# A fused attention and feed-forward kernel: ones matmuls at the start, the first pair sent by batch, the weights on another queue

### What does this kernel compute?

```python
def attn(hidden, ssm, Wq, Wk, Wv, Wsk, Wsv, Wo):       # hidden = layernorm(x), ssm = ctx_2048
    q = heads(concat([ssm, hidden], -1) @ Wq, 32)      # 32 query heads of 8
    k, v = heads(hidden @ Wk, 8), heads(hidden @ Wv, 8)
    ssm_k, ssm_v = heads(ssm @ Wsk, 8), heads(ssm @ Wsv, 8)
    kcat, vcat = concat([rep(ssm_k), rep(k)], 2), concat([rep(ssm_v), rep(v)], 2)
    # scores + alibi bias; window of 64 keys for ssm, of 32 for hidden; softmax over both
    return softmax(masked(q @ kcat.T / sqrt(8) + alibi)) @ vcat @ Wo

x = x + attn(layernorm(x), ctx_2048, ...)
# feed-forward: both weights rounded to {-1, 0, 1} with one scale each, activations to int8 steps per row
x = x + bitlinear(gelu(bitlinear(layernorm(x), w1)), w2)
```

### What was edited?

Six things. (1) TensorE multiplies a tile of ones by itself 40 times before its first wait for inputs. (2) The first pair's pieces are sent batch by batch: all of batch 0, then all of batch 1, each issue with half the bytes; the first batch's scores wait for `half_moved` alone, the second's for the whole pair. (3) The loads of `w1` and `w2` go from SyncE's queue to ScalarE's, behind `half_moved`; the second slot's tables go to ScalarE's queue too. (4) The squares, the sum, the scaling, clamping, rounding and transposing of the weights come later in the streams. (5) The second pair's rests of q and k, its repeated keys and its turned v stand at other steps between the first batch's maxima. (6) GpSimd spreads the first pair's v before it scales the weights.

```diff
-        WEIGHT_STEPS = {(2, 1): {6: 0, 9: 1}, (3, 0): {5: 2, 8: 3}}
+        WEIGHT_STEPS = {(2, 1): {8: 0, 10: 1}, (3, 0): {8: 2, 10: 3}}
...
+            def first_pieces(b, queries, rows):
+                for r in rows:
+                    if queries:
+                        ins = sp.dma_start(q_aug[data_rows(r), 0, :, b].rearrange("d h i x -> d h (i x)"),
+                                           q_split[:, Q_PART[r], NI * b:NI * b + NI].rearrange("p n g q -> p (n g q)"))
+                    else:
+                        ins = sp.dma_start(k_aug[data_rows(r), 0, :, b], k_split[:, K_PART[r], b])
+                    ins.then_inc(half_moved if b == 0 else q_moved[0] if queries else k_moved[0], 16)
...
             def first_pair():
                 load_ctx(1)
...
-                key_pieces(0)
+                sp.wait_ge(k_parts, 1)
+                first_pieces(0, False, range(NCOMB))
                 sp.wait_ge(q_high, 1)
-                query_pieces(0, [r for r in range(NCOMB) if Q_PART[r] == 0])
+                first_pieces(0, True, [r for r in range(NCOMB) if Q_PART[r] == 0])
...
+                first_pieces(1, True, range(NCOMB))
+                first_pieces(1, False, range(NCOMB))
                 load_ctx(2)
                 store_v(0)
-                sp.dma_start(w1_raw..., w1_d...).then_inc(w12_in, 16)
-                sp.dma_start(w2_raw..., w2_d...).then_inc(w12_in, 16)
                 load_v(0)
-                query_table(1)
-                key_table(1)
...
# TensorE
-                        wait_moved(pe, q_moved, pair)
-                        wait_moved(pe, k_moved, pair)
+                        if pair == 0:
+                            pe.wait_ge(half_moved, 32 * NCOMB)
+                        else:
+                            wait_moved(pe, q_moved, pair)
+                            wait_moved(pe, k_moved, pair)
+                    if s == 1:
+                        wait_moved(pe, q_moved, 0)
+                        wait_moved(pe, k_moved, 0)
...
-                        if (has_a and u == 1 and 0 < J and k == 4) or (J, u, k) == (0, 0, 7):
+                        if (has_a and u == 1 and 0 < J and k == (7 if J == 1 else 4)) or (J, u, k) == (0, 0, 7):
                             turn_v(J)
...
-                        if at == (2, 0) and k == 3:
+                        if at == (2, 0) and k == 6:
                             pe.wait_ge(w_sq, 2)
...
+            pe.wait_ge(ones_ready, 1)
+            for _ in range(40):
+                pe.matmul(bank_t[1][:, 0:P], ones[:], ones[:], start=True, stop=True)
             pe.wait_ge(id_in, 16)
...
# ScalarE
-                        if (J, u, k) == (1, 1, 11):
+                        if (J, u, k) == (2, 0, 4):
                             act.wait_ge(w12_in, 32)
                             ...  # the two squares
-                        if (J, u, k) == (2, 0, 11):
-                            round_weights(0)
-                            round_weights(1)
-                        if (J, u, k) == (2, 1, 1):
-                            round_weights(2)
-                            round_weights(3)
+                        if (J, u, k) == (2, 1, 2):
+                            for m in range(4):
+                                round_weights(m)
...
+                        if (J, u, k) == (1, 0, 5):
+                            act.wait_ge(half_moved, 32 * NCOMB)
+                            act.dma_start(w1_raw..., w1_d...).then_inc(w12_in, 16)
+                            act.dma_start(w2_raw..., w2_d...).then_inc(w12_in, 16)
...
+                    if at == (1, 0):
+                        act.dma_start(q_aug[DATA_ROWS:P, 1]..., qc_d).then_inc(tab_in[1], 16)
+                        act.dma_start(k_aug[DATA_ROWS:P, 1]..., kc_d).then_inc(tab_in[1], 16)
...
# GpSimd
                 if J == 1:
+                    spread_v(0)
                     pool.wait_ge(w_ms, 1)
...
-                if 1 <= J <= NPAIR:
+                if 2 <= J <= NPAIR:
                     spread_v(J - 1)
...
# VectorE
+                        if hk == 3 and at == (1, 1):
+                            rest_of_q(1)
-                        if hk == 2 and u == 1 and 0 < J < NPAIR:
+                        if hk == (5 if J == 1 else 2) and u == 1 and 0 < J < NPAIR:
                             rest_of_k(J)
-                        if hk == 6 and u == 1 and 0 < J < NPAIR:
+                        if hk == (7 if J == 1 else 6) and u == 1 and 0 < J < NPAIR:
                             repeat_keys(J)
...
-                        if hk == 2 and at == (2, 0):
+                        if hk == 7 and at == (2, 0):
                             weight_scales()
-                        if hk in (4, 5, 6, 7) and at == (2, 0):
-                            clamp_weights(hk - 4)
+                        if hk < 4 and at == (2, 1):
+                            clamp_weights(hk)
...
-                    if u == 0 and has_a:
+                    if u == 0 and has_a and J != 1:
                         rest_of_q(J)
```

More of the change, by code:

```diff
@@ L209, in xattn_ffn @@
         y_out = k1[:, 4096:5120].bitcast(F32).rearrange("p (s d) -> p s d", s=2)
+        half_moved = sem("half_moved")
         x_first, x_rest, x_second, x_third, id_in, wq_in, wkv_in, wo_in, w12_in = (sem(n) for n in (
@@ L375, in first_pair @@
                 sp.dma_start(x_all[:, 4:6, :], x_d[4:6].rearrange("b t d -> t b d")).then_inc(x_third, 16)
-                key_pieces(0)
+                sp.wait_ge(k_parts, 1)
+                first_pieces(0, False, range(NCOMB))
                 sp.wait_ge(q_high, 1)
-                query_pieces(0, [r for r in range(NCOMB) if Q_PART[r] == 0])
+                first_pieces(0, True, [r for r in range(NCOMB) if Q_PART[r] == 0])
                 sp.wait_ge(q_mid, 1)
-                query_pieces(0, [r for r in range(NCOMB) if Q_PART[r] == 1])
+                first_pieces(0, True, [r for r in range(NCOMB) if Q_PART[r] == 1])
                 sp.wait_ge(q_parts, 1)
-                query_pieces(0, [r for r in range(NCOMB) if Q_PART[r] == 2])
+                first_pieces(0, True, [r for r in range(NCOMB) if Q_PART[r] == 2])
+                first_pieces(1, True, range(NCOMB))
+                first_pieces(1, False, range(NCOMB))
                 load_ctx(2)
                 store_v(0)
[L385 to L388, removed]
                 load_v(0)
-                query_table(1)
-                key_table(1)
             def body(J):
@@ L831, in body @@
                             normalise(1, 1)
+                        if (J, u, k) == (1, 0, 5):
+                            act.wait_ge(half_moved, 32 * NCOMB)
+                            act.dma_start(w1_raw.rearrange("p (a d) -> p a d", a=8), w1_d.rearrange("(a p) d -> p a d", p=P)).then_inc(
+                                w12_in, 16)
+                            act.dma_start(w2_raw.rearrange("p (a f) -> p a f", a=2), w2_d.rearrange("(a p) f -> p a f", p=P)).then_inc(
+                                w12_in, 16)
                         if u == 0 and has_a and k == 7:
@@ L849, in body @@
                     at = (J, u)
+                    if at == (1, 0):
+                        act.dma_start(q_aug[DATA_ROWS:P, 1].rearrange("p h b i x -> p (h b i x)").bitcast(U16), qc_d).then_inc(
+                            tab_in[1], 16)
+                        act.dma_start(k_aug[DATA_ROWS:P, 1].rearrange("p h b x -> p (h b x)").bitcast(U16), kc_d).then_inc(
+                            tab_in[1], 16)
                     if at == (NPAIR, 1):
```

### Where does the old version spend its time?

One profiled execution on the slowest core, in us unless ns is written; L12 is line 12 of the kernel. 1 busy time (PEld: TensorE's weight loads), 2 busy tenths in 40 slices (PEclk: granted clock), 3 DMA queues, 4 the chain that ended last, 5 costly groups with the idle time before them and its releaser, 6 DMA issues.

```text
span 320.9 us, 8588 instructions
## 1 busy us (share of the span) xinstructions
PE 255.3 (80%) x3356; PEld 191.8 (60%) x3362; DVE 231.6 (72%) x684; ACT 184.2 (57%) x296; POOL 129.8 (40%) x215
## 2 busy tenths in 40 slices
PE   0775749498879789979979987997778777998995
PEld 0554537376656576667657666765556555676773
DVE  5161665739757977786797778679899955989772
ACT  3160562966557647654673765565534658676872
POOL 8501306724402270530260071039747541695431
PEclk9998756877999799999999999999999989999999
DMA  8945995964751432243044025004200000011111
GB/s 241 231 134 158 343 223 144 243 151 132 172 149 55 115 88 62 58 130 82 5 133 133 5 80 141 16 26 140 72 8 6 0 5 2 16 50 35 51 49 65
DMA packets 25655, 31.68 MB, mean 99 GB/s; under 512 B 3120, under 2 KB 21808, under 8 KB 25136
## 3 DMA queue, kind: packets, MB, share of 16 engines
q1 hardware_dynamic: 24512, 30.16, 35.0%
q10 hardware_dynamic: 1104, 0.98, 1.0%
HBM read 16.79 MB, written 3.15 MB: 62 GB/s over the span
## 4 chain that ended last, share of the span: by engine, by line
PE 36%; DVE 26%; ACT 10%; DMA 9%; SPq 7%; POOL 6%; issue 5%; ACTq 1%; POOLq 0%; DVEq 0%
PE psum L564 7%; DVE neg_max L1109 6%; PE psum L451 5%; PE psum L464 4%; DVE neg_max L1107 3%; ACT probs L786 3%; DMA q_aug<-nm_rows 3%; DMA q_aug<-in_L_ffn_w_dram 3%; PE psum L695 3%; PE psum L705 3%; PE psum L440 3%; PE psum L683 2%; SPq L420 2%; DVE ffn_s L1332 2%; DVE turned L1130 2%
## 5 line engine op out<-in xcount | busy, mean ns | idle before, releaser
L786 ACT ACTIVATE probs<-psum 128x512 f32<-128x512 f32 x128 | 71.3, 596 | 53.2 <-PE psum L516 47.5
L1107 DVE TENSOR_REDUCE neg_max<-psum 128x3 f32<-128x192 f32 x128 | 44.4, 347 | 39.7 <-PE psum L489 38.9
L1109 DVE TENSOR_REDUCE neg_max<-psum 128x2 f32<-128x320 f32 x128 | 61.3, 479 | 0.0
L973 POOL TENSOR_TENSOR q_split<-wq_both,q_split 64x1024 bf16<-64x1024 f32 x7 | 14.9, 2126 | 99.0 <-ACT q_split L759 99.0
L516 PE MATMUL psum<-q_aug,k_aug 121*128 121x128 bf16 x384 | 37.7, 225 | 9.3 <-DMA q_aug<-nm_rows 4.8
L484 PE MATMUL psum<-k_aug,q_aug 118*128 118x64 bf16 x128 | 26.0, 203 | 15.8 <-DVE neg_max L1109 8.8
L451 PE MATMUL psum<-act_t,wq_both 128*128 128x256 f32 x128 | 35.8, 422 | 3.1 <-ACT act_t L740 2.5
L516 PEld LDWEIGHTS psum<-q_aug,k_aug 121*128 121x128 bf16 x384 | 25.7, 100 | 20.4 <-ACT probs L786 9.0
L487 PE MATMUL psum<-k_aug,q_aug 118*128 118x160 bf16 x128 | 30.7, 242 | 0.0
L489 PE MATMUL psum<-k_aug,q_aug 118*128 118x160 bf16 x128 | 30.7, 241 | 0.0
L451 PEld LDWEIGHTS psum<-act_t,wq_both 128*128 128x128 f32 x128 | 25.5, 212 | 8.1 <-ACT act_t L740 3.9
(11 more groups left out here) (123 smaller groups left out, 542.7 us busy)
## 6 DMA issues: line engine op xcount, KB each, us to landing
q_aug<-q_split SPq DMA_DIRECT2D x48, 128.0 KB
k_aug<-k_split SPq DMA_DIRECT2D x48, 92.0 KB
q_aug<-in_q_const_dram SPq DMA_DIRECT2D x3, 1280.0 KB, 10.1
k_aug<-in_k_const_dram SPq DMA_DIRECT2D x3, 920.0 KB, 14.8
ctx_in<-in_ctx_dram SPq DMA_DIRECT2D x8, 256.0 KB, 3.8
q_aug<-in_L_ffn_w_dram SPq DMA_DIRECT2D x2, 1024.0 KB, 9.2
out_dram<-k_aug SPq DMA_DIRECT2D x16, 128.0 KB, 1.7
v_stage<-v_scratch SPq DMA_DIRECT2D x8, 192.0 KB
```

Of the source, the lines that this page charges most:

```text
L786: nc.scalar.activation(probs[:, t % 2, grp, :], bank_t[grp % 2], ACT.Exp).then_inc(exp_done, 1)
L1107: nc.vector.tensor_reduce(neg_max[:, 0:3, hk:hk + 1], bank[:, 0:192].rearrange("p (a b) -> p a b", a=3), AX.X, ALU.max, negate=True)
L1109: nc.vector.tensor_reduce(neg_max[:, 3:5, hk:hk + 1], bank[:, 192:512].rearrange("p (a b) -> p a b", a=2), AX.X, ALU.max, negate=True).the ...
```

### What were the times without the change?

| | before |
|---|---|
| median of 3 runs | 324.05 us (323.69 to 326.66) |
| profiled execution, its own time | 322.88 us |
| span of its profile | 320.9 us |
| mean granted TensorE clock | 0.941 |
| PE busy | 255.3 us (80%) |
| DVE busy | 231.6 us (72%) |
| ACT busy | 184.2 us (57%) |
| POOL busy | 129.8 us (40%) |

### What happened to the run time?

The kernel now needs 3.2% more time.

| | before | after |
|---|---|---|
| median | 323.87 us (323.64 to 326.66, 4 runs) | 335.15 us (332.54 to 337.09, 4 runs) |
| ratio after / before | | 1.032, 95% interval 1.023 to 1.041 |
| profiled execution, its own time | 322.88 us | 332.54 us |
| span of its profile | 320.9 us | 330.7 us |
| mean granted TensorE clock | 0.941 | 0.933 |

What follows compares the result with a forecast made beforehand. It took pair 0 to bound the opening and summed 1.0 + 2.8 + 0.4 = 4.2 us, about 4.5 with later waits, carried to the end: 319.5 us, 80% range 314.5 to 324.5.

Steps and rivals of the forecast that it cites:

- in the sum: Whole kernel: 1.0 us at the first maxima, 2.8 us in the queues and 0.4 us from the squares, together 4.2 us gained.
- the 0.4 us of the sum: Ahead of batch 0's maxima rows: squares moved into ScalarE's 3.82 us wait cost nothing there and free some 0.4 us earlier.
- its way to the other side: Opening: loads beside batch 1's pieces land these 4 us late, maxima stall, third pair is pushed; 327 us; over 1% slower 0.11.
- Ones matmuls: Opening on TensorE: a warm start saves about 1.1 us on transposes and 1.9 on the projection, 3.0 us to first key pieces.
- before the inputs land: Start of TensorE: the condition that the ones matmuls reach its higher level before the first inputs arrive.
- Split by batch: First pair's pieces: batch 0 there near 26.5 us, batch 1 near 34 after twelve more issues, about 1 us later than before.
- the landing: Batch 1's pieces in the opening: the time allowed from issue to arrival, about 2 us.
- 1 us of gain: End of batch 0's maxima: what remains of the early start after VectorE gives most back waiting for the second pair.
- Queues: Second pair's keys: with loads on ScalarE's queue, TensorE's 2.77 us wait at 64.4 us should go, gaining 2.8 us.

### Why was the prediction wrong?

It forecast 319.5 us, 4.5 us faster; the change made the kernel 11 us slower (335.15 against 323.87 us).

**The main cause was not in the sum.** It is the new place of the weight chain: the squares, scaling, clamping, rounding and transposing of the feed-forward weights, which the change moved later in every engine's stream. With that alone put back the changed kernel took 325.87 us, 9.3 us less (8.0 us less when each is set against the kernel before as measured on the same chip); with it alone moved the old kernel took 328.6 us, 5.6 us more. Most of it is the transposes of the rounded weights. They were moved behind the last transposed scores of a step, where the second waits for ScalarE's copy of the first (1.29 and 1.21 us in two steps) and the next maxima rows stand behind both; with one line putting them back the kernel took 328.61 us, 6.5 us less (5.6 us in the same comparison). A smaller part, 2.4 us, is left for the rest of the chain. The trace has ScalarE rounding for 4.9 us in front of batch 1's exponents while TensorE waits 3.26 us for them; that this wait makes up the smaller part is likely and not shown, since no run moves the rounding alone.

The step of the prediction that failed is that it put the late rounding and transposes at nothing, without a reason. It followed only the squares out of this chain. These it had right: they fill ScalarE's wait ahead of the first exponents, which began 0.6 us after the first transposed scores did, and with only the chain moved in the old kernel the first maxima rows came 0.43 us earlier, the 0.4 us of the sum. It did not ask of the other members what stands behind them in their engine's stream at the new place. It named the clamps and the scaling in its way to the other side, for the third pair (batches 4 and 5); the loss came earlier, at the rows of batches 2 and 3.

**Ones matmuls, 3.0 us of gain forecast up to the first keys: 0.5 us late instead.** They do bring the higher level: the projection took 1.99 us instead of 3.79. But 40 products are 80 passes and took 10.91 us, so the first transposes started at 11.82 us instead of 8.55, and the loss of 3.3 us ate the gain behind it. With the ones left out the first keys were sent 0.2 us later and the kernel took 336.55 us, with an interval that overlaps that of the changed kernel; so they are not the cause of the loss, and whether they gain a little stays open. The step that failed is "before the inputs land": it was assumed, not summed.

**Split by batch: the pieces of batch 1 forecast near 34 us; its query pieces landed at 40.6.** Twelve issues more were counted rightly as 7.8 us, and although all began 3.5 us later than assumed, the last query piece, for which the second pair waits, was issued at 31.19 us, no later than the 32.2 us assumed for the whole batch, as the changed kernel sends the queries of batch 1 before its keys. The issuing was not what failed. The term that was too small is the landing: about 2 us in the sum, 9.4 us measured. The DMA engines were full from 32 to 38 us (share 1.01 to 1.02), with the weight loads issued at 29.6 and 30.0 us among the pieces. Already before the change there were 5.7 us between the twelfth issue's end and the end of this wait (27.4 and 33.06 us). With the loads held back all pieces, keys too, were there by 38.62 us, at most 2.4 us after the last issue began. The prediction named this crowding in its way to the other side, with 4 us. VectorE did stand in the middle of the maxima, for 8.17 us, and the first maxima rows came 5.5 us late where 1 us of gain was forecast.

**But a late opening is partly absorbed.** With the chain back and this opening kept, the kernel lost 3.3 us, though its first maxima rows were 7.1 us late: the distance was still 7.0 us at batch 1 and 3.6 at batch 2. The old kernel's own wait of 2.77 us for the second pair's keys, ahead of batch 2's scores, is gone in this run; that it took up most of the difference is read from the traces, not shown by a run of its own. With the split undone the changed kernel took 334.6 us, no gain that can be measured, though its first maxima rows came 2.4 us earlier. The stop of 9.94 us, the longest wait in the opening, was not the main cause. What the 3.3 us consist of, the ones, the split, the loads' queue or the second pair's work at other steps, no run takes apart.

**Queues: the wait of 2.77 us went, as forecast, but no gain of 2.8 us came of it.** With the opening 5.5 us late the second pair's scores were also asked for later. The long issues did not vanish either: they moved from the v store (its two issues took 6.99 us together, now 1.15 to 1.38) to the second pair's q pieces (six issues in 4.01 us, now 6.74).

### What carries over to other kernels?

Before moving an operation to a later place, read at the new place what follows it in the same engine's stream: work that filled a wait for nothing can hold up exponents that TensorE waits for, and two users of one buffer in a row put the copy between them on the path. Compare milestones batch by batch rather than the longest wait: here everything but the weight chain, a stop of 10 us with it, cost 3.3 us at the end, and steps that each looked harmless cost about 8. A warm-up must be sized against the time when the inputs land, and two loads sent from another queue still share the DMA engines with the pieces that are waited for.

### What did the runs show of the hardware?

The ones brought TensorE to its higher level (2.4 GHz) within the run of ones: of the 80 passes 12 fell in the stretch from 3 to 5 us and 20 in each of the next two stretches of 2 us. The granted clock of these stretches is 1.00 throughout, so this is seen in the counts alone. After TensorE had stood still from 34.2 us on, the granted clock was 0.50, the level of 1.2 GHz, from 36 to 56 us, and 0.59 from 56 to 60 us; eight matmuls of the q projection took 3.29 us there, and 1.97 us later in the same kernel.

VectorE's small subtractions were slowed beside GpSimd. The two tensor_tensor operations of batch 1's maxima split took 0.71 and 0.83 us while GpSimd scaled the weights (four operations in 4.41 us), and 0.20 and 0.30 us with the weight chain put back, where GpSimd was spreading v in shorter operations. The Trainium skill says, in "SBUF — State Buffer", section Who interferes with whom, that a tensor_tensor with both inputs in SBUF contends with GpSimd's reads; these durations agree.

An issue of a DMA is not always 0.65 us: with 4.2 MB queued by ScalarE, six issues of SyncE took 14.07 us, 9.33 us of them the first alone, and they ended at 60.77 us, about when the last of the queued loads had landed (60.5 us).
